# Another table of counts for weaving two batch lanes in a four-layer cross-attention kernel

**Profiler page.** One profiled execution on the slowest core, in us unless ns is written; L12 is line 12 of the kernel. 1 busy time (PEld: TensorE's weight loads), 2 busy tenths in 40 slices (PEclk: granted clock), 3 DMA queues, 4 the chain that ended last, 5 costly groups with the idle time before them and its releaser, 6 DMA issues.

```text
span 771.0 us, 13189 instructions
## 1 busy us (share of the span) xinstructions
PE 682.8 (89%) x5498; PEld 535.8 (69%) x5498; DVE 407.3 (53%) x814; ACT 353.6 (46%) x711; POOL 107.2 (14%) x140
## 2 busy tenths in 40 slices
PE   6698798887999999999977979978899999999996
PEld 5486675556889677679854867745488966776894
DVE  1837815836755464443358385375556656452425
ACT  3503263374561647555254224524664325665534
POOL 0100000273000113310001000005610002333000
PEclk9889999598999999999997979986899999999999
DMA  7042000020204000040410020000220220000000
GB/s 288 27 177 83 2 2 28 1 77 1 76 1 164 1 1 2 1 159 26 162 43 1 0 82 3 1 28 2 76 76 1 79 86 1 2 1 1 1 1 27
DMA packets 6842, 34.54 MB, mean 45 GB/s; under 512 B 1536, under 2 KB 3072, under 8 KB 5248
## 3 DMA queue, kind: packets, MB, share of 16 engines
q1 hardware_dynamic: 5344, 26.85, 9.4%
q10 hardware_dynamic: 1440, 6.86, 2.4%
HBM read 32.66 MB, written 1.05 MB: 44 GB/s over the span
## 4 chain that ended last, share of the span: by engine, by line
PE 73%; DVE 18%; ACT 6%; issue 1%; DMA 1%; SPq 0%; DVEq 0%; ACTq 0%
PE ps_B L721 5%; PE ps_A L936 4%; PE ps_B L936 4%; PE ps_A L721 3%; PE ps_A L899 3%; PE ps_B L899 3%; PE ps_A L1013 2%; PE ps_A L734 2%; PE ps_B L734 2%; PE ps_B L1013 2%; PE ps_B L1063 2%; PE ps_A L1051 2%; PE ps_A L1063 2%; PE ps_B L1051 2%; PE ps_B L1092 2%; PE ps_A L1092 2%
## 5 line engine op out<-in xcount | busy, mean ns | idle before, releaser
L1694 DVE TENSOR_REDUCE max_A<-ps_A 128x2 f32<-128x512 f32 x64 | 40.2, 683 | 20.1 <-PE ps_A L862 12.2
L561 POOL TENSOR_TENSOR xv_A<-big_A 128x256 f32<-128x256 f32 x24 | 17.5, 738 | 223.8 <-ACT big_A L1366 116.5
L561 POOL TENSOR_TENSOR xv_B<-big_B 128x256 f32<-128x256 f32 x24 | 18.5, 777 | 215.1 <-ACT big_B L1370 114.9
L1694 DVE TENSOR_REDUCE max_B<-ps_B 128x2 f32<-128x512 f32 x64 | 39.8, 683 | 16.3 <-PE ps_B L862 10.2
L1185 ACT ACT_TABLE_LOAD x31 | 39.8, 1283 | 0.6
L721 PE MATMUL ps_B<-q_B,kz_B 128*128 128x256 f32 x264 | 36.1, 301 | 3.2 <-DVE q_B L1585 3.2
L721 PE MATMUL ps_A<-q_A,kz_A 128*128 128x256 f32 x264 | 36.4, 297 | 2.6 <-DVE q_A L1585 2.0
L899 PE MATMUL ps_A<-q_A,kz_A 64*128 64x256 f32 (+1 forms) x320 | 32.4, 310 | 6.7 <-ACT big_A L1370 3.2
L721 PEld LDWEIGHTS ps_B<-q_B,kz_B 128*128 128x128 f32 x264 | 34.9, 207 | 4.4 <-DVE q_B L1585 3.4
L721 PEld LDWEIGHTS ps_A<-q_A,kz_A 128*128 128x128 f32 x264 | 34.2, 199 | 4.4 <-DVE q_A L1585 2.2
L899 PE MATMUL ps_B<-q_B,kz_B 64*128 64x256 f32 (+1 forms) x320 | 33.3, 316 | 4.2 <-ACT big_B L1370 3.8
(11 more groups left out here) (394 smaller groups left out, 1659.7 us busy)
## 6 DMA issues: line engine op xcount, KB each, us to landing
ffn_w<-in_l1m SPq DMA_DIRECT2D x2, 3072.0 KB, 10.6
ffn_w<-in_l2f SPq DMA_DIRECT2D x2, 3072.0 KB, 10.6
attn_w<-in_l1a SPq DMA_DIRECT2D x2, 2048.0 KB, 9.6
v_B<-in_l1d ACTq DMA_DIRECT2D x2, 1408.0 KB, 5.9
v_A<-in_l1d ACTq DMA_DIRECT2D x2, 1408.0 KB, 6.5
attn_w<-in_l2q SPq DMA_DIRECT2D x2, 1024.0 KB, 4.9
attn_w<-in_l2q SPq DMA_DIRECT2D x4, 512.0 KB, 4.6
v_A<-in_gm SPq DMA_DIRECT2D x2, 512.0 KB, 4.8
```

Of the source, the lines that this page charges most:

```text
L561: nc.gpsimd.tensor_tensor(L.key_sums(a, i), p[:, 0:S], p[:, S:2 * S], ALU.add)\
L1694: last = nc.vector.tensor_reduce(mx[:, :, h], L.ps[:, h % 4, :].rearrange("p (q k) -> p q k", q=ST), AX.X, ALU.max)
```

**Old kernel.**

- median of three runs: 773.86 us
- the profiled execution: 772.78 us
- its span, first to last instruction: 771.0 us
- busy in the span: PE, DVE, ACT, POOL: 682.8, 407.3, 353.6, 107.2 us
- mean granted TensorE clock: 0.937

**Computes.**

```
L0  x = rmsnorm(x + sigmoid([x, c] @ Wg + b) * c),  c = softmax(x m' / 16) m,  m = ctx @ Wm
L1  x = x + self-attention(rmsnorm(x))        causal, 16 heads of 16, rotary, two experts by token
    x = x + cross-attention(rmsnorm(x), ctx)  16 heads of 8
    x = x + expert feed-forward(rmsnorm(x))   silu(x Wgate) * (x Wup) @ Wdown, hidden 688, two experts
L2  x = x + tanh(a) * latent attention(layernorm(x), ctx)   16 heads of 64, keys masked
    x = x + tanh(f) * gelu(layernorm(x) @ W1) @ W2          hidden 1024
L3  the formula of L0 with its own weights
```

**Patch.** Only `ORDER` is another. The counts of all four engines change together. Replaying the two tables piece by piece gives where the follower stands on PE when the leader takes a certain piece. Pieces are counted from the lane's `self_qkv`, which is 0. "54 (s8)" means that 54 pieces of the follower are already in the queue and the next is its piece 54; s0 to s14 are the eight score pieces of the cross attention and w0 to w3 its weighings.

| leader's piece | pass 1 before | pass 1 after | pass 2 before | pass 2 after |
|---|---|---|---|---|
| 18 turn_max (self) | 13 | 10 | 10 | 10 |
| 31 cross keys | 24 | 19 | 19 | 19 |
| 38 cross_queries | 32 | 25 | 25 | 25 |
| 44 scores for maxima | 38 | 32 | 37 | 30 |
| 48 turn_max (cross) | 40 | 32 | 39 | 37 |
| 54 s8 | 48 | 39 | 46 | 42 |
| 60 w3 | 52 | 46 | 51 | 48 |
| 61 cross_dense | 54 (s8) | 48 (turn_max) | 53 (s6) | 50 (s2) |
| 63 first experts_up | 60 (w3) | 54 (s8) | 60 (w3) | 57 (s12) |
| 66 experts_up | 60 | 60 | 60 | 60 |
| 97 scores for maxima (latent) | 80 | 75 | 91 | 83 |
| 101 turn_max (latent) | 91 | 91 | 97 | 91 |
| 127 latent_dense | 120 | 120 | 122 | 120 |

From piece 9 to piece 38 the follower's places of pass 1 after are, number by number, those of pass 2 before. From piece 39 on the places of both passes are new. DVE's and ACT's tables shift with them: after the change DVE takes nearly all of the follower's pieces 28 to 49 (the norm after self_dense, and the cross maxima) behind the leader's last cross maximum. POOL does all 16 heads of B's cross attention and then all 16 of A's in pass 1, where before two of A's stood between B's. The requests for an ACT table set go from 31 to 35: two more in each pass, where exponentials of the follower's cross attention and silus of the leader's experts now alternate. No other instruction is added or taken away.

```diff
--- before.py
+++ after.py
@@ -135,33 +135,33 @@
     "PE": [
-        0, 1, 2, 1, 1, 1, 4, 3, 1, 1, 1, 2, 2, 1, 2, 1, 1, 1, 1, 7, 5, 1, 2, 3, 1, 2, 1, 2, 2, 2, 1, 1, 1,
-        1, 2, 1, 2, 3, 1, 1, 1, 2, 1, 3, 2, 1, 1, 1, 2, 1, 1, 4, 3, 1, 2, 1, 3, 1, 2, 4, 1, 3, 1, 1, 1, 1,
-        2, 1, 1, 1, 1, 1, 2, 2, 2, 3, 1, 1, 1, 2, 2, 1, 2, 1, 2, 1, 4, 8, 1, 4, 1, 4, 1, 8, 1, 4, 1, 1, 2,
-        2, 3, 1, 1, 1, 6, 1, 3, 2, 7, 2, 4, 1, 1, 1, 3, 2, 1, 2, 1, 2, 2, 1, 1, 1, 1, 3, 2, 2, 2, 2, 4, 1,
-        3, 1, 2, 2, 2, 2, 2, 2, 1, 1, 1, 2, 2, 1, 2, 1, 2, 2, 1, 1, 4, 1, 3, 1, 2, 5, 8, 1, 1, 1, 3, 3, 1,
-        1, 1, 1, 2, 2, 3, 2, 1, 1, 2, 1, 2, 2, 1, 1, 3, 3, 1, 1, 1, 1, 8, 5, 1, 2, 1, 1, 4, 1, 4, 1, 1, 1,
...
+        0, 1, 2, 1, 1, 1, 4, 3, 1, 2, 1, 1, 2, 1, 2, 1, 1, 1, 1, 7, 4, 1, 2, 1, 1, 4, 1, 4, 1, 1, 1, 1, 2,
+        1, 2, 3, 2, 3, 1, 3, 1, 2, 1, 1, 1, 4, 2, 1, 2, 1, 2, 1, 2, 2, 1, 1, 1, 1, 1, 5, 1, 1, 4, 2, 1, 2,
+        1, 1, 1, 2, 2, 1, 1, 1, 1, 1, 2, 1, 2, 1, 2, 1, 4, 1, 3, 1, 1, 1, 2, 3, 1, 4, 1, 5, 1, 9, 1, 3, 2,
+        1, 1, 1, 2, 3, 3, 2, 3, 2, 12, 2, 4, 1, 1, 1, 3, 2, 2, 2, 2, 2, 2, 3, 1, 2, 1, 2, 1, 1, 1, 1, 2, 1,
+        2, 1, 2, 1, 3, 2, 2, 1, 1, 1, 1, 1, 1, 1, 1, 2, 2, 1, 2, 1, 2, 2, 1, 1, 4, 1, 3, 1, 2, 5, 8, 1, 1,
+        1, 2, 3, 2, 1, 1, 1, 2, 2, 3, 2, 1, 1, 2, 1, 2, 1, 1, 2, 1, 1, 2, 2, 1, 1, 1, 1, 8, 5, 1, 2, 1, 1,
...
     "ACT": [
-        0, 1, 2, 1, 1, 1, 2, 1, 1, 1, 1, 1, 2, 1, 1, 2, 1, 1, 1, 4, 5, 8, 1, 3, 2, 3, 2, 4, 2, 1, 2, 1, 5,
-        1, 4, 1, 2, 1, 1, 2, 4, 13, 1, 2, 2, 2, 4, 4, 4, 1, 4, 1, 2, 8, 4, 2, 2, 4, 3, 2, 3, 1, 2, 1, 2, 1,
-        4, 3, 3, 3, 1, 3, 1, 8, 12, 1, 3, 2, 2, 9, 1, 3, 11, 1, 3, 3, 2, 1, 2, 2, 6, 1, 1, 1, 1, 1, 1, 1, 1,
-        1, 3, 2, 1, 1, 2, 1, 2, 2, 1, 1, 1, 1, 3, 2, 4, 5, 18, 1, 2, 4, 1, 2, 1, 4, 1, 3, 2, 9, 1, 2, 14, 1,
...
+        0, 1, 2, 1, 1, 1, 2, 2, 2, 1, 2, 1, 1, 2, 1, 1, 1, 4, 5, 18, 1, 2, 4, 1, 2, 1, 4, 1, 3, 2, 6, 3, 1,
+        4, 1, 2, 1, 2, 2, 10, 3, 1, 4, 1, 6, 1, 2, 1, 2, 4, 4, 4, 2, 3, 2, 1, 4, 3, 2, 2, 6, 3, 3, 3, 2, 9,
+        1, 2, 8, 1, 3, 2, 2, 2, 3, 7, 1, 2, 2, 1, 9, 1, 3, 3, 2, 1, 2, 1, 1, 1, 5, 1, 1, 1, 1, 1, 1, 1, 1,
+        1, 3, 2, 1, 1, 2, 1, 1, 1, 1, 1, 1, 1, 1, 1, 3, 2, 4, 5, 18, 1, 2, 4, 1, 2, 1, 4, 1, 1, 2, 9, 3, 1,
...
     "DVE": [
-        0, 1, 1, 1, 1, 1, 2, 2, 2, 2, 2, 1, 1, 1, 1, 1, 1, 6, 3, 2, 1, 4, 2, 4, 2, 4, 2, 4, 1, 1, 14, 6, 1,
-        3, 4, 1, 2, 4, 1, 6, 1, 4, 1, 3, 17, 17, 4, 2, 5, 2, 3, 2, 5, 2, 2, 5, 1, 5, 4, 1, 1, 1, 4, 1, 3, 2,
-        2, 1, 1, 7, 1, 4, 11, 1, 4, 1, 1, 2, 2, 2, 1, 1, 1, 3, 7, 1, 1, 1, 1, 1, 1, 1, 1, 1, 1, 1, 1, 1, 1,
-        1, 2, 2, 1, 1, 2, 2, 3, 3, 6, 2, 2, 1, 4, 1, 4, 1, 4, 1, 4, 1, 1, 15, 1, 3, 9, 1, 4, 4, 1, 1, 3, 2,
...
+        0, 1, 1, 1, 1, 2, 2, 1, 2, 2, 2, 1, 1, 1, 1, 1, 1, 6, 2, 2, 1, 4, 1, 4, 1, 4, 1, 4, 1, 1, 15, 1, 3,
+        9, 1, 8, 1, 8, 1, 1, 23, 1, 1, 14, 1, 2, 3, 2, 5, 1, 2, 1, 4, 2, 1, 1, 1, 2, 2, 4, 1, 5, 4, 1, 6, 1,
+        4, 1, 1, 12, 1, 2, 7, 1, 6, 1, 3, 2, 2, 2, 1, 1, 1, 3, 7, 1, 1, 1, 1, 1, 1, 1, 1, 1, 1, 1, 1, 1, 1,
+        1, 2, 2, 1, 1, 2, 2, 3, 3, 6, 2, 2, 1, 4, 1, 4, 1, 4, 1, 4, 1, 1, 15, 1, 3, 9, 1, 11, 1, 1, 3, 1, 1,
...
     "POOL": [
-        0, 1, 1, 1, 1, 14, 2, 2, 14, 8, 8, 9, 10, 1, 16, 16, 8, 8, 8, 8],
+        0, 1, 1, 1, 1, 16, 16, 8, 8, 9, 10, 1, 16, 16, 8, 8, 8, 8],
```

**Predicted.** PE's queue was taken to bound the span, with DVE the bound from `cross_queries` to `turn_max`. Terms of -5.1 - 4.7 + 2.6 + 1 - 1 = -7.2 us gave a span of 763.8 and 766.7 us predicted, range 757 to 779.

**After the run.** The kernel now needs 1.4% less time.

The kernel takes 762.16 us (median of 4 runs, 761.80 to 765.70) against 773.56 us for the kernel before (4 runs). The ratio is 0.9857, with a 95% interval of 0.9821 to 0.9894. In a later series the same table gave 761.41 us (6 runs) against 772.37, ratio 0.9863 [0.9838, 0.9889]. The forecast was 766.7 us in a range of 757 to 779: the direction and the range held, and the gain was 4 us larger than forecast.

What follows compares the result with a forecast made beforehand.

Steps and rivals of the forecast that it cites:

- a chain of 26 to 30 us: Cross attention, each pass: the follower's stretch from `self_dense` to `turn_max`, put at 28 us; a sign of being right.
- Part 1: Self-attention of pass 1: the leader reaches `cross_queries` 8.96 us earlier, no gain by itself.
- Part 2: Cross attention: `cross_dense` 10.6 us earlier in pass 1, 8 in pass 2; 4.7 and 5.1 won after deferred pieces.
- the slower rival: Cross attention: a follower's chain of 32 us or more leaves nothing won; median 779 to 784.8 us; chance 0.20.
- The deferral: Expert stage: follower pieces put off into it cost PE 5.9 us in pass 1 and 2.9 in pass 2.
- part 3: Expert stage: four more table loads and PE's waits on the follower's exponentials cost 1.3 us a pass, 2.6 in all.
- Part 4: Follower's chain in cross attention: its DVE work beside POOL's additions costs 2 us a pass, bounds 0 and 4.
- Part 5: Latent stage of pass 2: holding the follower back costs 1 us, between 0 and 2.8.
- Part 6: PE's clock in thin stretches: a gain of 1 us, bounds a gain of 8 and a loss of 3.
- no change: Expert stage: each microsecond of the leader's lead is paid back as follower pieces with waits; 771 to 776 us; chance 0.21.
- The larger gain: Follower's chain takes 25 us instead of 28 and the clock gives 3 more; about 758 us; chance 0.14.

Runs made afterwards that it cites:

- head_again: Changed kernel, but in pass 1 DVE copies the leader's last cross head output before the follower's last three maxima; 763.99 us, ratio 0.9882 to the kernel before.
- p2_cross: Kernel before, with the new counts only in pass 2 up to the leader's expert stage; 772.28 us, ratio 0.9968 to the kernel before.
- p2_latent: Kernel before, with the new counts only in pass 2 behind the expert stage; 772.25 us, ratio 0.9981 to the kernel before.
- p2_only: Kernel before, with the old counts in pass 1 and the new ones in pass 2; 770.75 us, ratio 0.9957 to the kernel before.
- fill: Changed kernel plus 10 needless matmuls of 0.5 us in each pass where PE is thin; 767.15 us, ratio 0.9930 to the kernel before.

**Why the prediction was right, and where it missed.**

Of the signs that the prediction named, a chain of 26 to 30 us and 35 loads came true. The expert windows were to be longer by 2 to 6 us and were longer by 2.0 and shorter by 0.1, and the milestones lie up to 5 us beside their places (`cross_dense` at 163.56 for 159, and at 536.31 for 540). One sign of being wrong came true as well: the clock fell in other windows than before.

**Part 1 (predicted 8.96, measured 6.2 us).** The order of pass 2 was carried over piece by piece, and its price was not. Behind the follower's `turn_max` of the self-attention the two agree, 15.61 and 15.60 us. Ahead of it pass 1 takes 62.04 us and pass 2 59.32, and most of this lies in one stretch, from the leader's `turn_max` to the follower's, first after in pass 1 and then before in pass 2:

```profile
83.48:101.66 18.18, 17.78 (x264) 15.20 (x264) 10.28 (x36) 7.29 (x17) 0.00 (x0) 0.82 0.01 3
```

```profile
462.92:479.37 16.45, 15.61 (x265) 12.70 (x265) 10.16 (x36) 7.29 (x17) 0.00 (x0) 1.00 0.01 2
```

One record of PE apart it is the same work, at a granted clock of 0.82 instead of 1.00. The prediction took a measured window as the price of an order, and it was the price of an order at one clock.

**Part 2, up to `cross_dense`.** The leader's maxima are freed of the follower's work as predicted, a little less in pass 1 (-2.2 for -2.9) and a little more in pass 2 (-5.6 for -4.6). DVE's busy time in these two windows fell from 15.64 and 15.89 us to 11.60 and 13.34. The follower's chain was put at 28 us and took 27.4 and 26.1. So the slower rival, a chain of 32 us or more, didn't come about. That the leader's maxima had made it 32.7 is not shown, and in pass 2 the runs speak against it. The two chains of before ran at a granted clock of 0.69 and 0.76, the two after at 0.93; of before, in pass 2:

```profile
507.99:536.74 28.75, 21.89 (x194) 14.72 (x192) 21.19 (x39) 11.05 (x21) 8.58 (x13) 0.76 0.06 19
```

`head_again` has the leader's last eight maxima out of that chain and a clock of 0.78, and its 29.39 us are no shorter. The size of 28 us was right, but in pass 2 it goes with the clock and not with the order; in pass 1 the two changed together, and no run separates them. What the order does bring in pass 2 is that the leader's `cross_dense` follows the end of the chain by 2.1 us (536.31 after 534.24) and not by 11.3 (548.01 after 536.74).

**The deferral and part 3 (predicted 5.9 + 1.3 and 2.9 + 1.3, measured 2.0 in pass 1 and 1.8 in `p2_cross`).** This is the step that was mis-sized most. In pass 2 the deferred pieces are as large as they were counted: the two pairs and the weighing behind the first `experts_up` run from 551.35 to 552.01 and from 553.62 to 555.73, 2.8 us. That they lengthen the window by less is due to the clock. Nearly all of the difference lies ahead of the follower's `cross_dense`, where PE has no gap in either kernel; of the kernel before and then of `p2_cross`:

```profile
560.89:574.08 13.19, 13.19 (x108) 12.30 (x109) 5.16 (x9) 8.08 (x10) 1.21 (x2) 0.88 0.13 40
```

```profile
552.98:567.89 14.91, 14.91 (x148) 12.73 (x149) 5.43 (x9) 12.51 (x17) 4.79 (x7) 1.00 0.01 2
```

The stretch is 1.7 us longer with 2.8 us of pieces more, and its clock is 1.00 instead of 0.88. In pass 1 the same stretch goes from 20.28 us at 0.85 to 23.57 at 0.93, 3.3 us for the 5.9 that were counted. So the pieces were priced rightly at full clock and laid upon a window whose old length held half-speed time. PE's idle time in the two expert windows also went down, from 6.14 to 4.13 and from 5.44 to 3.93 us, but that isn't the deferral: `p2_cross`, which has it, is idle for 5.51 us, and `p2_latent`, which hasn't, for 3.93. Both passes lost the two waits for ACT in the latent stage, 1.6 us. For the loads 2.6 us were taken and nothing is seen of them in PE's waits. That they were mostly hidden was right, though it was close to wrong: ACT had 1.0 us of room left in 16.2 us of pass 2, and seven further loads cost 1.1 us each.

**Part 4 (2 us a pass, within the 28).** POOL's additions met almost none of the follower's DVE work. In pass 2 its addition, square and scaling took 0.69, 0.69 and 0.88 us, within 0.01 of before. In pass 1 one instruction was lengthened, to 0.99 us for what takes 0.43:

```profile
144.38 0.99 DVE L1551 TENSOR_TENSOR probs_A<-probs_A 128x256 f32<-128x256 f32 x1
```

**Part 5 (+1, measured -1.7).** The sign was wrong. With the follower held back PE no longer waits for two ACT steps of the leader, 1.6 us.

**Part 6 (-1, bounds of a gain of 8 and a loss of 3).** The fall did move, as the prediction thought it might. Three windows of before, 130 to 142, 142 to 165 and 165 to 178 us:

```profile
130.00:142.00 12.00, 7.98 (x42) 4.71 (x46) 11.73 (x21) 1.27 (x3) 0.00 (x0) 0.67 0.15 44
142.00:165.00 23.00, 19.59 (x224) 13.00 (x228) 12.03 (x22) 12.77 (x25) 13.31 (x19) 0.72 0.01 1
165.00:178.00 13.00, 10.97 (x126) 6.01 (x122) 7.45 (x9) 8.48 (x16) 7.25 (x11) 0.88 0.31 113
```

After, they are at 0.57, 1.00 and 0.51. In sum the mean clock is the same. Between the passes it cost: 338.56 to 420.05 us ran at 0.96 and takes 81.49 us, the same instructions after ran at 0.92 and take 83.49.

The two rivals with no gain fell with the expert windows (no change) and with the chain (slower). The larger gain was put on a chain of 25 us and on 3 us more from the clock; neither came, though the measured gain lies about halfway to it. Against the kernel's own spread the sizes of single stretches are less sure than the sum: a gain of 11.0 us was made of parts that a draw of the clock moves by 2 to 3 us each.

**What to carry to other kernels.**

A lead of one lane is worth what the next shared engine lets through: here neither the earlier arrival nor the better order behind it gained when it was spliced in alone in pass 1, and both together gained 5 us. Before work is put into a "full" stage, look at the clock that its old length was measured at, count the room of every engine there, and price the next step too: ACT took four more loads without a wait of PE, and seven further ones cost 1.1 us each. A window of a trace is a price only together with its granted clock, and two chains can be compared as orders only at like clocks.

**What the runs showed of the hardware.**

The same instructions in the same order take a longer or a shorter time by the draw of the clock. The follower's chain of pass 2, in `p2_cross` and then in `p2_only`, whose orders are the same up to there:

```profile
511.20:537.02 25.82, 20.52 (x233) 13.39 (x234) 16.17 (x31) 12.23 (x23) 11.43 (x16) 0.93 0.07 22
```

```profile
514.40:543.49 29.09, 23.73 (x232) 14.85 (x234) 16.17 (x31) 12.24 (x23) 11.42 (x16) 0.82 0.06 19
```

DVE, ACT and POOL are busy for the same time to 0.01 us, only PE's 20.52 become 23.73. One kernel spreads over 8.5 us (`p2_only`) to 10.2 us (`p2_cross`), and in these two the longer runs are by and large those with the lower mean clock; the kernel before spreads over 3.4 us on one chip and 5.6 in the longer series on the other. What decides which level a run draws was not found: the added matmuls of `fill` moved a fall, and where they raised the clock they cost as much as it gave. For a change worth 0.5%, twelve runs of each are still few.
